# The Fourier tokenizer's mode mixing moved from between its layers into the block pipeline, in two halves of the images

**Trace summary.** One profiled execution on the slowest core, in us unless ns is written; L12 is line 12 of the kernel. 1 busy time (PEld: TensorE's weight loads), 2 busy tenths in 40 slices (PEclk: granted clock), 3 DMA queues, 4 the chain that ended last, 5 costly groups with the idle time before them and its releaser, 6 DMA issues. The chain is left out here.

```text
span 10381.2 us, 166364 instructions
## 1 busy us (share of the span) xinstructions
PE 9334.9 (90%) x61004; PEld 5486.8 (53%) x61004; DVE 5266.0 (51%) x13243; ACT 4309.0 (42%) x8257; POOL 1327.8 (13%) x1748
## 2 busy tenths in 40 slices
PE   6887999799799898768789875999999999999998
PEld 3554444444444365334655564566666666666665
DVE  1443222222233365545322497777777777777764
ACT  1111122222233375434432222555555555555554
POOL 0110111011000023301000021111111111111110
PEclk6886999799799999768975587999999999999998
DMA  5665999699666502201000001444434343444342
GB/s 133 162 155 130 220 240 235 158 229 239 152 142 139 109 2 61 47 23 36 6 4 0 2 2 44 115 111 106 113 104 113 104 114 103 112 106 113 105 112 70
DMA packets 787061, 1108.38 MB, mean 107 GB/s; under 512 B 130484, under 2 KB 556756, under 8 KB 769362
## 3 DMA queue, kind: packets, MB, share of 16 engines
q1 hardware_dynamic: 735474, 927.20, 37.6%
q0 software_dynamic: 50816, 170.95, 4.9%
HBM read 754.61 MB, written 191.10 MB: 91 GB/s over the span
## 5 line engine op out<-in xcount | busy, mean ns | idle before, releaser
L2638 PE MATMUL pk_kv<-pk_wt,pk_table 128*128 128x384 f32 x8192 | 2978.5, 485 | 0.0
L3031 DVE SCALAR_TENSOR_TENSOR pk_wt<-pk_sc,pk_ex 128x768 f32<-128x768 f32 x2048 | 1956.3, 956 | 1092.2 <-ACT pk_ex L2804 1078.1
L2804 ACT ACTIVATE pk_ex<-pk_sc,pk_shift 128x768 f32<-128x768 f32 x2048 | 1837.9, 901 | 1096.4 <-PE pk_sc L2626 1096.4
L2638 PEld LDWEIGHTS pk_kv<-pk_wt,pk_table 128*128 128x128 f32 x8192 | 1493.0, 189 | 686.2
L535 PE MATMUL ft_pa<-ft_img,ft_conv_w 96*32 96x504 f32 (+1 forms) x9216 | 1212.8, 618 | 32.5 <-DMA ft_img<-ft_acts_scratch 32.5
L2626 PE MATMUL pk_sc<-pk_stack,pk_sel 96*128 96x384 bf16 x4096 | 1007.9, 327 | 2.4 <-DVE pk_wt L3031 1.3
L663 ACT ACTIVATE ft_vtmp<-ft_pa,ft_conv_b 128x512 f32<-128x512 f32 x384 | 264.0, 687 | 1392.7 <-PE ft_pa L542 1392.7
L2626 PEld LDWEIGHTS pk_sc<-pk_stack,pk_sel 96*128 96x128 bf16 x4096 | 376.2, 99 | 578.0 <-issue 313.6
L788 DVE SCALAR_TENSOR_TENSOR ft_anew<-ft_vtmp 128x512 f32<-128x512 f32 x512 | 356.1, 696 | 600.7 <-ACT ft_vtmp L663 583.8
L535 PEld LDWEIGHTS ft_pa<-ft_img,ft_conv_w 96*32 96x32 f32 x9216 | 295.4, 112 | 631.0 <-issue 626.9
L542 PE MATMUL ft_pa<-ft_inv_w,ft_zt 128*128 128x256 f32 x2048 | 589.8, 412 | 0.0
(11 more groups left out here) (476 smaller groups left out, 13179.9 us busy)
## 6 DMA issues: line engine op xcount, KB each, us to landing
ft_img<-ft_acts_scratch SPq DMA_DIRECT2D x1152, 256.0 KB
pk_table<-in_pk_table_dram SPq DMA_DIRECT2D x128, 2048.0 KB, 8.4
pk_stack<-pk_piece SPq DMA_DIRECT2D x3072, 48.0 KB, 2.2
ft_acts_scratch<-ft_anew POOLq DMA_DIRECT2D x192, 512.0 KB, 6.9
ft_lines_scratch<-ft_y POOLq DMA_DIRECT2D x200, 256.0 KB, 5.0
ft_y<-ft_lines_scratch SPq DMA_DIRECT2D x400, 128.0 KB, 7.3
ft_img<-in_x_dram SPq DMA_DIRECT2D x384, 72.0 KB
f_share<-f_share_scratch SPq DMA_DIRECT2D x32, 768.0 KB, 8.1
```

Source lines behind the costliest of these rows:

```text
L2638: mm = pe.matmul(KV[u][:, 0:TG], table[:, u, 2 * c + k, :], wt[:, g % 3, k, :], start=(c == 0 and k == 0), stop=(c == STEPS - 1 and k == 1))
L2804: act.activation(ex[:, g % 2], SC[g % 2][:, :, 0:TG], ACT.Exp, bias=shift[:]).then_inc(ex_ready, 1)
L3031: dve.scalar_tensor_tensor(wt[:, g % 3], SC[g % 2][:, :, 0:TG], 0.0, ex[:, g % 2], ALU.is_ge, ALU.mult).then_inc(wt_ready, 1)
```

**Timings so far.**

- time, median of 3 runs: 10362.24 us (10340.02 to 10370.66)
- profiled execution, its own time: 10382.98 us
- its span in the trace: 10381.2 us
- mean granted TensorE clock: 0.888
- TensorE busy: 9334.9 us (90%)
- VectorE / ScalarE / GpSimd busy: 5266.0 / 4309.0 / 1327.8 us
- bytes moved by DMA: 1108.38 MB

**Task.**

```python
def _L0_tok_ref(x, input_grid, P_w, P_b, spec_wr, spec_wi, conv_w, conv_b, Q1_w, Q1_b, Q2_w, Q2_b):
    h = jnp.concatenate([grid, x], axis=-1) @ P_w + P_b        # 2 grid + 3 colours -> 32
    h = jnp.transpose(h, (0, 3, 1, 2))
    for i in range(nl):                                        # 4 layers
        h_ft = jnp.fft.rfft2(h)
        w_c = spec_wr[i] + 1j * spec_wi[i]
        out_modes = jnp.einsum('bixy,ioxy->boxy', h_ft[:, :, :mx, :my], w_c)   # 16 x 16 modes
        spec = jnp.fft.irfft2(out_modes, s=(H, W))
        conv = lax.conv_general_dilated(h, conv_w[i], (1, 1), 'SAME', ...)     # 3 x 3
        conv = conv + conv_b[i][None, :, None, None]
        h = leaky(spec + conv)
    h = leaky(jnp.transpose(h, (0, 2, 3, 1)) @ Q1_w + Q1_b)
    return (h @ Q2_w + Q2_b)[..., 0]
```

**Change tried.**

- The loops over layers become one loop over the 64 groups; the forward transforms of a layer's last groups run inside the next layer.
- `mix` works on 32 images at a time. Half 0 of the next layer is mixed at groups 10 and 11 of this layer, half 1 of this layer at its groups 2 and 3, one part in each of blocks 4 to 7. The very first half is mixed ahead of the loop. It uses the banks `pz`.
- `load_wall` loads the weights of the next layer in eight parts in groups 4 to 7, `negate` works in eight parts in group 7, `store_mixed` stores one half at groups 4 and 12.
- `along_h` and the store of its modes move from blocks 5 and 6 to block 7.
- In layer 0 grid and bias become 27 more rows of the taps (54 in place of 27), loaded with every block; `cmap` is gone, and ScalarE adds the bias as in other layers.
- The final outputs `hout` lie in `fall`, at partitions 0 and 32.

```diff
+        def mixing(m):
+            l, g = layer(m), m % NG
+            if g in (2, 3):
+                return l, 1, 4 * (g - 2)
+            if g in (10, 11) and l + 1 < LAYERS:
+                return l + 1, 0, 4 * (g - 10)
+            return None
...
         def load_img(B):
...
-                        sp.dma_start(img[9 * dy:9 * dy + 9, B % RING], d["x27"][g, :, :, rows, :]).then_inc(img_in[B % RING], 16)
+                        sp.dma_start(img[18 * dy:18 * dy + 18, B % RING], d["x18"][g, :, :, rows, :]).then_inc(img_in[B % RING], 16)
...
+            def load_wall(l, k):
+                c2, c, mh = ((0, 1), (0, 0), (1, 0), (1, 1))[k // 2] + (k % 2,)
+                if l >= 1:
+                    sp.wait_ge(mix_done, 16 * l)
+                p0 = 64 * mh + 32 * c
+                sp.dma_start(wall[p0:p0 + 32, 32 * c2:32 * c2 + 32, :],
+                             (d["wr"] if c == c2 else d["wi"])[l, :, :, 128 * mh:128 * mh + 128]
+                             ).then_inc(wall_in[0 if k < 2 else 1], 16)
+
+            def store_mixed(l, u):
+                for x in range(2):
+                    sp.wait_ge(mix_kept[x], 16 * l + 8 * u + 8)
+                samples = slice(32 * u, 32 * u + 32)
+                for k in range(4):
+                    sp.dma_start(mixed[samples, :, 2 * (k % 2) + k // 2, :].rearrange("s o m -> o s m"),
+                                 fall[32 * k:32 * k + 32, samples, :]).then_inc(mixed_out[u], 16)
...
+            for B in range(AHEAD):
+                load_img(B)
             for n in range(2):
                 load_lines(n)
             for g in range(NG):
                 load_modes(0, g)
...
+            store_mixed(0, 0)
+            load_d2(0)
+            load_d2(1)
+            for m in range(GROUPS):
+                l, g = layer(m), m % NG
+                for b in range(NB):
+                    B = NB * m + b
+                    if B + AHEAD < NB * GROUPS:
+                        load_img(B + AHEAD)
+                    if b == 0 and g == 4:
+                        store_mixed(l, 1)
+                    if b == 0 and g == 12 and l + 1 < LAYERS:
+                        store_mixed(l + 1, 0)
+                    if b == 2 and 2 <= m < FORWARD + 2:
+                        load_modes(layer(m - 2) + 1, (m - 2) % NG)
+                    if b == 3 and 1 <= m < FORWARD + 1:
+                        load_lines(unit(m - 1))
+                    if b in (0, 4) and 4 <= g < 8 and l + 1 < LAYERS:
+                        load_wall(l + 1, 2 * (g - 4) + b // 4)
+                    if b == 5 and m + 2 < GROUPS:
+                        load_d2(m + 2)
...
+            def mix(l, u, q, banks, names):
...
+                for j in range(16):
                     for mh in range(2):
...
+            for q in range(8):
+                mix(0, 0, q, *((pz, ("pz0", "pz1")), (pa, ("pa0", "pa1")))[q % 2])
+            turn_mixed(0)
...
+            for m in range(GROUPS):
+                n = unit(m)
+                for b in range(NB):
+                    B = NB * m + b
+                    taps(B)
...
+                    if b == 7 and 1 <= m <= FORWARD:
+                        along_h(n - 1)
+                    if b >= 4 and mixing(m):
+                        l, u, q = mixing(m)
+                        mix(l, u, q + b - 4, pz, ("pz0", "pz1"))
...
         def leaky(B):
...
-                if layer(m) == 0:
-                    dve.wait_ge(conv_done, B + 1)
-                    dve.wait_ge(cmap_ready, NB)
-                    dve.tensor_tensor(v, pa[B % 2][:], cmap[:, 512 * b:512 * b + 512], ALU.add).then_inc(v_ready, 1)
                 dve.wait_ge(v_ready, B + 1)
```

More of the change, by code:

```diff
@@ L278, in load_modes @@
             def load_modes(l, g):
[L280 removed]
+                i, u = NG * l + g, half_of(g)
                 sp.wait_ge(mode_out[i % 2], 16 * (i // 2 + 1))
                 if l >= 1:
[L283 to L284 removed]
+                    sp.wait_ge(mixed_out[u], 64 * l)
                 for k in range(4):
@@ L287, in load_modes @@
                                  modes[4 * g:4 * g + 4, :, 2 * (k % 2) + k // 2, :].rearrange("s i m -> i s m")
[L288 to L304, removed]
+                                 ).then_inc(mode_in[u], 16)
+            def load_wall(l, k):
[13 more added lines that the diff above has]
+                                 fall[32 * k:32 * k + 32, samples, :]).then_inc(mixed_out[u], 16)
             def load_d2(m):
                 l, g = layer(m), m % NG
-                sp.wait_ge(mixed_out[0 if g < 2 else 1], 64 * (l + 1))
+                sp.wait_ge(mixed_out[half_of(m)], 64 * (l + 1))
                 if m >= 2:
@@ L318, in _ @@
             sp.dma_start(H[64:96, :, :], d["txt"]).then_inc(txt_in, 16)
-            for c2 in range(2):
-                load_wall(0, c2)
+            for k in range(8):
+                load_wall(0, k)
             sp.wait_ge(pad_zero, 1)
@@ L330, in _ @@
                 load_modes(0, g)
[L331 to L368, removed]
@@ L404, in reorder, with hand_over @@
                 e.then_inc(og_ready, 1)
+            def hand_over(g):
+                pool.wait_ge(q2_ready, NB * (g + 1))
+                for s in range(4):
+                    pool.dma_start(H[0:64, 4 * g + s, :],
+                                   hout[g % 2][s:s + 1, :].rearrange("p (h w) -> p h w", w=64)).then_inc(h_in[g % 2], 16)
             for n in range(2):
@@ L410, in _ @@
                 store_modes(i)
-            for m in range(FORWARD):
-                if first_in_layer(m):
-                    reorder(m)
+            reorder(0)
+            for m in range(GROUPS):
                 for b in range(NB):
-                    if b == 0 and not first_in_layer(m + 1):
+                    if b == 0 and m + 1 < GROUPS:
                         reorder(m + 1)
                     B, n = NB * m + b, unit(m)
-                    if b == 1 and not first_in_layer(m):
+                    if b == 1 and 1 <= m <= FORWARD:
                         store_line(n - 1, 3)
[L420 to L424, removed]
-                        store_modes(NG + m - 1)
[L426 to L437, removed]
+                    if m < FORWARD:
+                        if b in (3, 5, 7):
+                            store_line(n, b // 2 - 1)
+                        if b % 2 == 1:
+                            store_acts(B)
+                    if b == 7 and 1 <= m <= FORWARD:
+                        store_modes(NG + m - 1)
+                if m >= FORWARD + 1:
+                    hand_over(m - FORWARD - 1)
+            hand_over(NG - 1)
         @block.tensor
@@ L477, in along_h @@
                 mm.then_inc(f_done, 1)
[L479 to L484, removed]
-                    for mh in range(2):
[L486 to L492, removed]
+            def mix(l, u, q, banks, names):
+                if q == 0:
+                    pe.wait_ge(mode_in[u], 32 * NG * (l + 1))
+                    if u == 0:
+                        pe.wait_ge(wall_in[1], 96 * (l + 1))
+                        pe.wait_ge(w_neg, 8 * (l + 1))
+                for mh in range(2):
+                    take(names[mh], mix_kept[mh], 16 * l + 8 * u + q + 1)
+                for j in range(16):
+                    for mh in range(2):
+                        rows = slice(64 * mh, 64 * mh + 64)
+                        mm = pe.matmul(banks[mh][rows, 32 * j:32 * j + 32], wall[rows, :, 16 * q + j],
+                                       fall[rows, 32 * u:32 * u + 32, 16 * q + j],
+                                       start=True, stop=True, skip_group_check=True)
+                mm.then_inc(mix_done, 1)
             def turn_mixed(m):
@@ L524, in taps @@
                 take(f"pa{B % 2}", v_ready, B + 1)
-                pe.wait_ge(img_in[B % RING], 48 * (B // RING + 1 + NB // RING))
+                pe.wait_ge(img_in[B % RING], 48 * (B // RING + 1))
                 if l == 0:
                     for s in range(4):
-                        pe.matmul(pa[B % 2][32 * s:32 * s + 32, :], w0[:, 0, :], img[0:27, B % RING, s], start=True, stop=False,
+                        pe.matmul(pa[B % 2][32 * s:32 * s + 32, :], w0[:], img[0:54, B % RING, s], start=True, stop=False,
                                   skip_group_check=True)
@@ L554, in second_out @@
                 pe.wait_ge(q1_leaky, i + 1)
-                pe.matmul(pw[0:4, :], q2_w[:], xt[:, i % 2], start=True, stop=True).then_inc(q2_done, 1)
+                p0 = 32 * (i // NB % 2)
+                pe.matmul(pw[p0:p0 + 4, :], q2_w[:], xt[:, i % 2], start=True, stop=True, skip_group_check=True
+                          ).then_inc(q2_done, 1)
             pe.wait_ge(consts_in, 16 * len(consts))
             take("pz0", w0_ready, 1)
[L559 to L562, removed]
+            for t in range(9):
+                mm = pe.matmul(pz[0][0:54, 0:32], lift_t[:, t, :], conv_0[:, t, :], start=(t == 0), stop=(t == 8))
             mm.then_inc(w0_done, 1)
```

(226 more changed lines are left out.)

44 lines of the change are left out of this document (21 added, 23 removed).

**Outcome.** Run time went down by 0.52%.

The changed kernel takes 10309.61 us, the median of five executions; the kernel before took 10358.69 us beside it. Four of the five lie between 10293.25 and 10321.44 us, and the fifth, at a clock of 0.771, took 11390.87 us in a slow state of the chip and is left out of the comparison. The ratio is 0.9948 (95% interval 0.9932 to 0.9965): a gain of about half a per cent, some 50 us, where 370 us were forecast. The profiled execution took 10293.25 us, its span is 10291.5 us. In the two traces the last taps of the tokenizer start at 3579.1 us and at 3508.6 us, so the tokenizer ends 70 us earlier; the other 19 us between the two spans lie in stages that the change does not touch.

The account below looks back on a forecast made before the run. TensorE was taken to bound the tokenizer, the first 3,600 us. Boundaries 240, layer 0 85, weight stall 40 and prologue 45, less 40 for competing transfers, gave 370 us gained: 9,990 us, range 9,900 to 10,110.

Parts of the forecast that it names:

- layer 0: Tokenizer's first layer: 660 us become 575 with half a mixing, despite doubled image loads, as the line stall goes: 85 us gained.
- the price of the doubled mixing: Layer mixing in halves: 36 us at low clock now, twice the matmuls at full clock take 36; takes back 55 us.
- The boundaries: Between tokenizer layers: mixing the next layer's modes inside the running layer removes 296 us; 240 remain after the doubled mixing.
- The stall of the second groups of layers 1 and 2: After 1110 us and its twin in layer 2: loading weights in eight pieces should end the stall, 40 us gained.
- The cost of transfers moved into the layers: Inside the layers: the boundary's 16 MB per layer compete with DMA queues already at 0.97, 40 us back.
- The start of the program: Prologue before the layers: it loses the grid map and half a mixing, 45 us gained.
- The case named for slower: Transfers and doubled image loads starve TensorE: layers 1 and 2 take 1,690 us, ending near 10,460 us; slower had chance 0.03.

**Why the prediction was wrong.**

**The cause.** The change removed the 336 us that the layer boundaries cost, but put a mixing of twice as many small matmuls between the other work of TensorE, which in layers 1 to 3 was already full, and the groups with mixing gave back 287 us. With one matmul in place of each part of the mixing, and every copy, store and load kept, the kernel took 10038.95 us instead of 10309.61. A second loss came in layer 0, which was to shrink and did not. Of the 300 us by which the tokenizer missed the forecast gain, the mixing inside the loop makes some 160 (126 us in the forecast, 287 measured) and the rest of layer 0 some 125 (in the forecast 85 us of gain with 18 for half a mixing in it, so 103 without; a loss of 23 measured).

**The step that failed: the price of the doubled mixing.** The forecast took a layer's mixing, 36 us at the low clock, as 18 us of full-clock work, and twice as many matmuls as 36 us. A record of the mixing does not get faster with the clock: with 32 moving columns it took 62 ns at 0.50 and 66 ns at 1.00. With 64 it took 69 ns at 0.50, and 67 ns at 1.00 when half of the records were left. The trace of the kernel before already held this: at the start of its second mixing 140 records took 9.93 us at a clock of 0.82, 71 ns each. The price goes with the weight columns: with 32 of them instead of 64 a record took 38 ns, and the kernel 10135.33 us. So halving the images halved the moving columns, which saved nearly nothing, and doubled the weight loads, which were the price. A half costs 8 parts of 4.2 us, 34 us; a layer 67, not 36. By its own price the forecast had some 126 us for the mixing inside the loop (three and a half layers at 36); 56 parts of 4.2 us are 235, and with what came on top 287.

**A consequence that was not in the sum: the clock.** Two groups with mixing took 147.6 us in layer 1 at a clock of 0.81, where the same groups had 94.7 at 0.96; in layer 3, where the clock stayed at 1.00, 130.3 after 95.0. By that, 35 us of the 53 are the records, and the other 18 are put down to the clock. In the four such pairs of layers 1 and 2 together the same subtraction leaves some 58 us. This is an estimate: no run changed the clock alone. With half of the records, or with narrow weights, the clock there was 0.93 to 0.95. With the same records spread over the block it rose from 0.87 and 0.77 to 0.92 and 0.81 in the two groups, their time stayed (147.8 us), and the kernel took 10345.47 us, 36 more. Why layer 3 kept its clock was not tried.

**A second step that failed: layer 0.** The forecast let it shrink from 660 to 575 us, half a mixing included, since the bytes fit at the rate that layer 1 reached. The wait for lines did vanish (59.0 us in 14 waits before, none after) by moving the transform along the height two blocks later. But TensorE now waited 105.0 us for images, 7.5 before, the clock stayed at 0.82, and the groups without mixing took 505 us instead of 482. An average rate said that the bytes fit, not that they come in time. With the colours alone the wait was 50.3 us, those groups took 452 us and the kernel 10243.12 us: the doubled rows cost 66 us. With either size some four fifths of the wait stand before the last block of a group, whose images are issued behind the eight line loads of 128 KB. That their place in the queue makes the rest of the wait is read from the trace and was not tried.

**What was right.** The boundaries: 296 us were forecast as lost there beside the work done in them; with the mixing itself, 18 us a layer, that makes 350 to come out, and 336 did. The stall of the second groups of layers 1 and 2: 40 us forecast, 40 measured (132.8 to 93.1). The cost of transfers moved into the layers: 40 forecast, about 22 measured in the groups of layers 1 to 3 that do no mixing. The start of the program fell short: 45 us forecast, 28 measured. Its half of a mixing has as many matmuls as the whole one had, and ran for 33 us instead of 36, the same error in the price once more. The case named for slower, transfers that starve layers 1 and 2 to a clock of 0.75, did not come: the clock was under 0.90 in the groups with mixing alone (0.77 to 0.89), and TensorE waited for stored activations only 8.6 us in all.

**What to carry to other kernels.**

Before work is moved off a gap and onto a busy engine, price it as it stands there: count its instructions and take the time of one from rows at both clock levels, and do not scale a duration by the clock unless the rows show that it scales. When a batch is cut to make an overlap possible, ask which operand is loaded once per piece: here the weights of 256 modes were loaded twice, and this ate most of what the overlap had won. When one wait is removed, look for what is next in line: in layer 0 the wait for lines gave way to one for the images issued behind them.

**What the runs showed of the hardware.**

- A stream of fp32 matmuls with fresh weights each kept one pace at either level of the clock: 62 to 71 ns a record for 64 columns of weights, with 32 or 64 moving columns. With 32 columns of weights it was 38 ns, measured at the full clock with 32 moving columns.
- The granted clock fell to its lower level with no idle time of TensorE by the profile (147.6 busy us of 147.6 in two groups with mixing, clock 0.81): behind seven of the eight parts of the mixing it stood at 0.50, and 24 taps took 5.30 us. The same parts in layer 3 left it at 1.00.
- Spreading the same records in quarters over the block raised the clock only from 0.87 and 0.77 to 0.92 and 0.81 in the two groups, and cost 36 us in all.
- Images that were issued behind eight line loads of 128 KB came late: of 105 us of waiting for images in layer 0, some 80 stood before the blocks of these images.
